# Making the last layer's supports inside the spreading of their input, and loading the first rows first in the stage of weight products

## What was changed

`quantized_support` is removed as a stage. A new stage, `spread_support`, takes the place of the third layer's `spread_into` and of `quantized_support`: it spreads tile by tile, adds, takes the norm's moments of each tile at once and its scales for each pair of tiles, and makes the supports of a pair while the next pair is spread. TensorE's order is: spread the pair's first tile, four transposes for each of the previous pair's two tiles, spread the second tile, four products for each of the previous pair's two tiles. The buffers of normalised and quantised rows hold four tiles instead of two. The support tile is allocated earlier, and the norm stage ahead uses it as scratch instead of a buffer of its own. In `reproject` the load of w_qk moves from SyncE's queue to GpSimd's, GpSimd makes the identities before it loads weights, the first weight's load waits for the first group of rows, and SyncE's second group of rows waits for the first weight.

```diff
@@ -2156,8 +2156,8 @@
                     for h, source in enumerate(parts):
                         sp.dma_start(rows[:, i % 2, s, h], source.rearrange("(i t p) d -> i p t d", t=CH, p=P)[i]).then_inc(rows_in[i], 16)
 
-            sp.dma_start(wqk32, w_qk).then_inc(qk_in, 16)
             load(0)
+            sp.wait_ge(w_in[0], 16)
             load(1)
             for t in range(NT):
                 b = t % 2
@@ -2177,17 +2177,19 @@
 
         @block.gpsimd
         def _(pool):
+            pool.dma_start(wqk32, w_qk).then_inc(qk_in, 16)
+            for t, fill in ((id16, 1.0), (id_up, U_SPLIT)):
+                n = 0 if t is id16 else 2
+                nc.gpsimd.memset(t[:], 0.0).then_inc(ids, 1)
+                pool.wait_ge(ids, n + 1)
+                nc.gpsimd.affine_select(out=t[:], in_=t[:], compare_op=ALU.not_equal, fill=fill, base=0,
+                                        pattern=[[-1, P]], channel_multiplier=1).then_inc(ids, 1)
             for i, U in enumerate(weights):
+                if i == 0:
+                    pool.wait_ge(rows_in[0], 64)
                 if i >= 2:
                     pool.wait_ge(w_low, i - 1)
                 pool.dma_start(w32[:, i % 2].rearrange("p (c n) -> p c n", c=DT), U.rearrange("(c p) n -> p c n", p=P)).then_inc(w_in[i], 16)
-                if i == 0:
-                    for t, fill in ((id16, 1.0), (id_up, U_SPLIT)):
...
@@ -2599,97 +2601,149 @@
-def quantized_support(nc, sem, dims, keep, xs, wq, cols, out_q):
...
+def spread_support(nc, sem, dims, keep, A_T, parts, xs, scale, wq, cols, out_q):
...
+        h, hq = m.sb("h3", [P, 2 * CH, D]), m.sb("hq", [P, 2 * CH, D], BF16)
+        hT, s32 = m.sb("hqT", [P, 2, DT, P], BF16), m.sb("s32", [P, 2, D])
...
+        o_ps, tr_ps, s_ps = [m.ps(f"q_o{i}", [P, D]) for i in range(2)], [m.ps(f"q_tr{i}", [P, DT, P], BF16) for i in range(2)], [
+            m.ps(f"q_s{i}", [P, D]) for i in range(2)]
...
+        @block.tensor
+            def spread(t):
+                if t >= 2:
+                    pe.wait_ge(added, t - 1)
+                for k in range(NT):
+                    for s, part in enumerate(parts):
+                        last = nc.tensor.matmul(o_ps[t % 2][:], A_T(k, t), part[:, k, :], start=(k == 0 and s == 0),
+                                                stop=(k == NT - 1 and s == len(parts) - 1))
+                last.then_inc(mm, 1)
+
+            def turn(t):
+                pe.wait_ge(hq_ready, t + 1)
+                if t >= 2:
+                    pe.wait_ge(hT_ev, t - 1)
+                for c in range(DT):
+                    last = nc.tensor.transpose(tr_ps[t % 2][:, c, :], hq[:, t % (2 * CH), bass.ts(c, P)], keep["ident16"][:])
+                last.then_inc(hq_tr, 1)
+
+            def product(t):
+                pe.wait_ge(hT_ev, t + 1)
+                if t >= 2:
+                    pe.wait_ge(s_ev, t - 1)
+                for c in range(DT):
+                    last = nc.tensor.matmul(s_ps[t % 2][:], hT[:, t % 2, c, :], wq[:, c, :], start=(c == 0), stop=(c == DT - 1))
+                last.then_inc(s_mm, 1)
+
+            for c in range(NCH + 1):
+                for j in range(CH):
+                    if c < NCH:
+                        spread(CH * c + j)
+                    if c:
+                        for t in tiles(c - 1):
+                            (product if j else turn)(t)
 
         @block.scalar
         def _(act):
...
+            def levels(c):
+                act.wait_ge(var_ready, c + 1)
+                nc.scalar.activation(group(rstd, c), group(var, c), ACT.Sqrt).then_inc(rooted, 1)
+                act.wait_ge(scaled, c + 1)
+                for t in tiles(c):
+                    if t >= 2 * CH:
+                        act.wait_ge(hq_ready, t - 2 * CH + 1)
+                    nc.scalar.activation(h[:, t % (2 * CH)], xs[:, t, :], ACT.Relu, bias=nmr[:, t:t + 1],
+                                         scale=rstd[:, t:t + 1]).then_inc(h_ready, 1)
+
+            def turned(t):
+                act.wait_ge(hq_tr, t + 1)
+                if t >= 2:
+                    act.wait_ge(s_mm, t - 1)
+                nc.scalar.activation(hT[:, t % 2], tr_ps[t % 2][:], ACT.Copy).then_inc(hT_ev, 1)
+
+            def supports(t):
+                act.wait_ge(s_mm, t + 1)
+                if t >= 2:
+                    act.wait_ge(sq_ready, t - 1)
+                nc.scalar.activation(s32[:, t % 2], s_ps[t % 2][:], ACT.Relu, scale=cols[:, 1:2]).then_inc(s_ev, 1)
+
+            for c in range(NCH + 1):
+                if c:
+                    for t in tiles(c - 1):
+                        turned(t)
+                    for t in tiles(c - 1):
+                        supports(t)
+                if c < NCH:
+                    levels(c)
 
         @block.vector
         def _(dve):
...
+            def add(t):
+                dve.wait_ge(mm, t + 1)
+                v.scalar_tensor_tensor(out=xs[:, t, :], in0=o_ps[t % 2][:], scalar=scale, in1=xs[:, t, :], op0=ALU.mult,
+                                       op1=ALU.add).then_inc(added, 1)
+                dve.wait_ge(added, t + 1)
+                do(v.bn_stats(stats[:, t, :], xs[:, t, :]))
+                do(v.bn_aggr(mv[:, t, :], stats[:, t, :]))
+
+            def scales(c):
+                r, n, of = group(rstd, c), group(nmr, c), group(var, c)
+                dve.wait_ge(rooted, c + 1)
+                do(v.reciprocal(r, r))
+                do(v.tensor_tensor(n, r, r, ALU.mult))
+                do(v.tensor_tensor(n, n, of, ALU.mult))
+                do(v.tensor_scalar(n, n, -0.5, 1.5, ALU.mult, ALU.add))
+                do(v.tensor_tensor(r, r, n, ALU.mult))
+                v.scalar_tensor_tensor(out=n, in0=group(mv, c)[:, :, 0], scalar=-1.0, in1=r, op0=ALU.mult,
+                                       op1=ALU.mult).then_inc(scaled, 1)
+
+            def quantise(t):
+                a = h[:, t % (2 * CH)]
                 dve.wait_ge(h_ready, t + 1)
...
+                v.tensor_scalar(a, a, cols[:, 0:1], ACT_LEVELS, ALU.mult, ALU.min).then_inc(h_cut, 1)
                 dve.wait_ge(h_cut, t + 1)
...
+                if t >= 2 * CH:
+                    dve.wait_ge(hq_tr, t - 2 * CH + 1)
+                v.tensor_scalar(hq[:, t % (2 * CH)], a, ROUND, -ROUND, ALU.add, ALU.add).then_inc(hq_ready, 1)
+
+            def support(t):
+                dve.wait_ge(s_ev, t + 1)
+                v.tensor_scalar(s32[:, t % 2], s32[:, t % 2], ACT_LEVELS, ROUND, ALU.min, ALU.add).then_inc(s_cut, 1)
+                dve.wait_ge(s_cut, t + 1)
+                v.tensor_scalar(out_q[:, t, :], s32[:, t % 2], -ROUND, None, ALU.add).then_inc(sq_ready, 1)
+
+            for c in range(NCH + 1):
+                if c < NCH:
+                    for t in tiles(c):
+                        add(t)
+                    v.tensor_scalar(group(var, c), group(mv, c)[:, :, 1], LN_EPS, None, ALU.add).then_inc(var_ready, 1)
+                if c:
+                    for t in tiles(c - 1):
+                        support(t)
+                if c < NCH:
+                    scales(c)
+                    for t in tiles(c):
+                        quantise(t)
 
 
 def build(nc, ins, out):
@@ -2752,19 +2806,17 @@
 
         with Memory(nc) as g:
             wq, cols = g.sb("wq", [P, D // P, D], BF16), g.sb("cols", [P, 3])
-            y = g.sb("y", [P, NT, D])
+            y, support = g.sb("y", [P, NT, D]), g.sb("support", [P, NT, D], BF16)
             with Memory(nc) as s:
                 M = s.sb("M", [P, NT, N], F8)
                 term, X = s.sb("n_term", [P, NT, D]), s.sb("n_x", [P, NT, D])
-                x32 = s.sb("n_x32", [P, 8, D])
+                x32 = support[:].bitcast(F32).rearrange("p (t s) d -> p t (s d)", s=2)
                 stage(nc, norms, size, y, term, X, x32, (dram["base"], dram["za"], dram["x1"]), ins["L1_gnn_gamma"],
                       ins["L1_gnn_beta"], (M, dram["M"]), dinv)
                 parts, u = ([a[:].bitcast(F16)[:, :, k * D:(k + 1) * D] for k in range(2)] for a in (X, term))
                 stage(nc, spread_rows, "_l2", size, lambda k, t: M[:, k, bass.ts(t, P)], *parts, *u, dinv_half, (ins, wq, cols))
-                stage(nc, spread_into, "_l2", size, near, u, y, 1.0 / SPLIT)
-
-            support = g.sb("support", [P, NT, D], BF16)
-            stage(nc, quantized_support, size, keep, y, wq, cols, support)
+                stage(nc, spread_support, size, keep, near, u, y, 1.0 / SPLIT, wq, cols, support)
+
             stage(nc, spread_into, "_l3", size, near, (support,), y, cols[:, 2:3], to_dram=out)
```

More of the change, by code:

```diff
@@ L2599, in _ @@
             sp.wait_ge(rows_out, 16 * NT)
-def quantized_support(nc, sem, dims, keep, xs, wq, cols, out_q):
+def spread_support(nc, sem, dims, keep, A_T, parts, xs, scale, wq, cols, out_q):
     N, D, NT = dims
-    DT = D // P
-    ident16 = keep["ident16"]
+    DT, CH = D // P, 2
+    NCH = NT // CH
     with Memory(nc) as m:
```

(32 more changed lines are left out.)

## The program it belongs to

```python
h = jnp.maximum(_layernorm(x, axis=-1), 0.0)
x = x + _L0_gnn_ref(h, adj, ...)          # attention, four dense layers
h = jnp.maximum(_layernorm(x, axis=-1), 0.0)
x = x + _L1_gnn_ref(h, adj, ...)          # two steps: Xf = R @ Xf; Xa = A @ Xa; Z = Z + (Xf @ U1s[s] + Xa @ U2s[s])
h = jnp.maximum(_layernorm(x, axis=-1), 0.0)
x = x + _L2_gnn_ref(h, adj, adj)          # y = adj @ (normalised symmetric adj); y = y @ h
h = jnp.maximum(_layernorm(x, axis=-1), 0.0)
x = x + _L3_gnn_ref(h, adj, ...)

# in _L3_gnn_ref:
x = _act_quant(input, act_alpha, bit)
support = jnp.matmul(x / act_delta, weight_q / wgt_delta)
support = support * act_delta * wgt_delta
support = jax.nn.relu(support)
support_q = _act_quant(support, act_alpha2, bit)
output = jnp.matmul(adj / adj_scaling_factor, support_q / support_delta)
```

## The kernel as it stood

| | before |
|---|---|
| median of 3 runs | 2758.75 us (2755.28 to 2761.65) |
| profiled execution | 2759.07 us, span 2757.2 us |
| TensorE matmuls busy | 1909.8 us, 69% of the span |
| VectorE busy | 1741.7 us, 63% |
| ScalarE busy | 1144.5 us, 42% |
| granted TensorE clock, mean | 0.853 of full speed |

### One profiled run, no edit

One profiled execution on the slowest core, in us unless ns is written; L12 is line 12 of the kernel. 1 busy time (PEld: TensorE's weight loads), 2 busy tenths in 40 slices (PEclk: granted clock), 3 DMA queues, 4 the chain that ended last, 5 costly groups with the idle time before them and its releaser, 6 DMA issues. The chain is left out here.

```text
span 2757.2 us, 34115 instructions
## 1 busy us (share of the span) xinstructions
PE 1909.8 (69%) x12112; PEld 1160.4 (42%) x12112; DVE 1741.7 (63%) x4047; ACT 1144.5 (42%) x1410; POOL 120.6 (4%) x138
## 2 busy tenths in 40 slices
PE   2968888883736789988499874381907270399948
PEld 1648887882313334444244353240505130144423
DVE  4558999884647688861211179999999936721151
ACT  1558898973542235443222152553617130310040
POOL 0000000000000121110000010000000003000000
PEclk9989999995977899999799987695958685699959
DMA  5610101103114100000421212010100006000001
GB/s 183 251 47 24 27 23 34 31 12 119 31 62 172 39 24 24 20 22 18 142 72 66 69 18 45 4 24 0 20 6 16 10 12 256 16 0 1 0 0 61
DMA packets 90493, 137.98 MB, mean 50 GB/s; under 512 B 28664, under 2 KB 58232, under 8 KB 86648
## 3 DMA queue, kind: packets, MB, share of 16 engines
q1 hardware_dynamic: 78688, 122.26, 13.1%
q0 software_dynamic: 7232, 12.59, 2.2%
q10 hardware_dynamic: 4448, 1.57, 0.3%
HBM read 85.41 MB, written 50.99 MB: 49 GB/s over the span
## 5 line engine op out<-in xcount | busy, mean ns | idle before, releaser
L575 PE MATMUL acc<-VB,A 128*128 x2048 | 376.9, 254 | 75.3 <-DVE off L542 73.3
L575 PE MATMUL acc<-VB,off 128*128 x2048 | 375.2, 255 | 0.0
L450 ACT ACTIVATE step<-A,d_step 128x1024 bf16<-128x1024 f32 x256 | 274.9, 1141 | 36.8 <-DVE A L540 35.8
L1268 PE MATMUL xo_ps_s<-xs,yT_hi_s 128*128 128x512 f16 x1024 | 234.2, 388 | 19.0 <-ACT xo_s L1354 12.6
L575 PEld LDWEIGHTS acc<-VB,A 128*128 128x128 bf16 x2048 | 207.1, 101 | 92.3 <-issue 54.0
L1260 PE MATMUL ytr_s<-id_s,y_hi_s 128*128 128x128 f16 x512 | 40.5, 242 | 284.5 <-ACT y_hi_s L1338 284.5
L575 PEld LDWEIGHTS acc<-VB,off 128*128 128x128 bf16 x2048 | 203.5, 99 | 2.9
L1566 DVE SCALAR_TENSOR_TENSOR work_s<-AT,mid_i_s 128x2048 f16<-128x2048 f32 x84 | 192.9, 2346 | 0.0
L1098 PE MATMUL o_ps_l<-n_x,M 128*128 128x512 f16 x512 | 113.6, 386 | 105.7 <-ACTq L1104 105.7
L540 DVE TENSOR_TENSOR A<-step,AT 128x2048 bf16<-128x2048 bf16 x128 | 156.0, 1219 | 31.4 <-ACT step L450 31.4
L1268 PEld LDWEIGHTS xo_ps_s<-xs,yT_hi_s 128*128 128x128 f16 x1024 | 100.9, 100 | 142.9 <-ACT xo_s L1354 15.4
(11 more groups left out here) (384 smaller groups left out, 3573.3 us busy)
## 6 DMA issues: line engine op xcount, KB each, us to landing
adj_rows<-in_adj SPq DMA_DIRECT2D x16, 1024.0 KB, 5.4
adj<-adj_rows SPq DMA_DIRECT2D x16, 512.0 KB, 2.9
A<-s_rows SPq DMA_DIRECT2D x8, 1024.0 KB, 7.0
sym_rows<-adj SPq DMA_DIRECT2D x16, 512.0 KB, 4.5
enc<-num SPq DMA_DIRECT2D x16, 260.0 KB, 4.5
enc_in<-enc SPq DMA_DIRECT2D x16, 260.0 KB, 2.7
A<-in_x SPq DMA_DIRECT2D x1, 4096.0 KB, 16.2
xs<-in_x SPq DMA_DIRECT2D x1, 4096.0 KB, 16.8
```

The costliest lines, as they stand in the source:

```text
L450: nc.scalar.activation(step[:, k % 2, e, :], s_bc[:, b, half * HALF:(half + 1) * HALF], ACT.Sigmoid, bias=keep["d_step"][:, bass.ds(h * NT ...
L575: return nc.tensor.matmul(acc[j][:, g, :], (on, off)[g][:, (2 * i + k) % SLOTS, e, bass.ts(j, P)], VB[:, h % 2, 4 * i + 2 * k + e, g].rear ...
L1268: nc.tensor.matmul(o_ps[:], yT_hi[:, t % 2, k, :], x[:, k, :], start=(k == 0 and s == 0), stop=False)
```

## Forecast, written ahead of the run

The prediction took TensorE to bound the second last spreading. From 2758.75 us it took 57 us, 50 between the last two spreadings and 7 in the weight products' loads: 2701.75, said as 2702 us, between 2691 and 2712.

## Timing with the edit

Change in run time: -2.2%.

| | before | after |
|---|---|---|
| median | 2759.2 us (2755.28 to 2761.65, 4 runs) | 2697.46 us (2696.02 to 2700.37, 4 runs) |
| profiled execution, its span | 2759.07 us, 2757.2 us | 2697.27 us, 2695.1 us |
| TensorE matmuls busy | 1909.8 us, 69% | 1889.8 us, 70% |
| VectorE busy | 1741.7 us, 63% | 1750.6 us, 65% |
| ScalarE busy | 1144.5 us, 42% | 1146.7 us, 43% |

The ratio is 0.9779 with a 95% interval of 0.9762 to 0.9796: 61.7 us less, where 57 had been forecast (2702 us, between 2691 and 2712).

A forecast was written before the change was run, and what follows sets the result against it.

The forecast's parts named there:

- Step 1: Second last spreading: TensorE bounds it, 110.59 of 111 us, VectorE works only 10.38 us, so most supports fit under it.
- Step 2: Second last spreading: TensorE still pays for supports in full, products of 12 tiles (10.3 us) and turns of 14 (3.8), 14.1 us.
- Step 3: Behind that spreading the last pair stays exposed: 8 us additions to quantising, 4.5 turning and products, 3 eviction to barrier, 15.5 us.
- The stretch as a whole: Between second last and last spreading: 79.7 us exposed, less 14.1 inserted work and 15.5 for the last pair, saves 50 us.
- Step 4: Start of the weight products: first rows land 9 us sooner, later second rows give about 2 back, net 7 us saved.
- The feared way to the slower side: Interleaved spreading held at half speed by pair chain or fallen TensorE clock: adds 111 us, ends near 2813; slower 0.03.

## Afterwards

### Why the prediction was right

The forecast was 57 us less; 61.7 were measured (56 to 66 by the interval), inside the range.

**The main cause of the gain** is overlap. Between the last two spreadings (products of adj with all rows, bound by TensorE) stood 79.7 us in which the last layer's supports were made and TensorE, VectorE and ScalarE waited for each other; now that work runs while TensorE spreads, and only the last pair of tiles stands alone, 14.1 us. Part of it is TensorE's clock: among waits it worked at a granted clock of 0.52, beneath the spreading it does the same at 1.00. From one spreading's start to the next its idle time fell from 42.5 to 7.8 us and its busy time from 147.9 to 132.2 us. The change of the supports alone, with the loads as before, made the kernel 53.2 us faster. The very same pair by pair code put in a stage of its own behind the spreading again took 79.7 us, and that kernel was no faster than one with only the loads changed (2751.23 and 2750.04 us): the code is not leaner, its gain comes from where it stands.

**Step 1, the spreading is bound by TensorE and can hide the others' work: right.** VectorE's work in it rose from 10.4 to 52.3 us, ScalarE's from none to 27.2, and TensorE stayed busy for 117.10 of 117.10 us at a granted clock of 1.00. The forecast's spare time (8 us from a pair's last matmul to its quantised rows, against 8.6 us of TensorE work meanwhile) held: in the kernel after the chain takes some 7.3 us, and a pair's last quantised rows are ready at 2530.94 (2530.51 plus 0.43), 1.2 us before TensorE turns them at 2532.12. A matmul there starts every 216 ns. The Trainium skill, TensorE: Matmul & The Clock Gate, section "Wait — 56ns, not 53.3ns?", has 215.7 ns from start to start for 512 columns at 2.4 GHz, and the traces agree: in the old spreading 512 of them took 110.59 us.

**Step 2, TensorE pays for the supports in full, 14.1 us: right.** The spreading with the work inside it takes 125.8 us in the kernel with only the supports changed, the plain spreading 112.1: 13.7 us.

**Step 3, 15.5 us stay exposed: right within 1.4 us.** They were 14.1 to 14.3 in two kernels: a wait of 4.75 us for the last pair's rows behind 1.7 us of products, then turns and products at a falling clock (0.76 on average), eviction, rounding and the barrier.

**The stretch as a whole: 50 us forecast (79.7 less 14.1 less 15.5), 52.1 by the traces.** Of the 2 us, 1.4 are the last pair's chain, which was sized too long, and 0.4 TensorE's inserted work. The traces of before and after alone would have said 50.5 us, for a reason outside the sum: in that one execution the old spreading began at full clock (1.00 in its first 7.2 us) and its 512 matmuls took 110.68 us. Three other executions of the same code took 112.37 us; their first 7.2 us had a clock of 0.76, behind the same 3.6 us of idle time. The new spreading began at the lower clock too (0.81 in its first 8.8 us), so against the one trace the gain looked 1.6 us smaller than it is. The Trainium skill, TensorE: Matmul & The Clock Gate, section "What's actually happening", says that the same kernel has a different number of slow matmuls at its start from run to run, and the traces show the like at the start of a stage inside the kernel: 34 matmuls of the same code stand in the first 7.2 us in one execution and 26 in three others.

**Step 4, the loads: 7 us forecast, 8.1 measured alone (4.4 to 11.0), but not by the forecast's way; that the sum came out is partly luck.** The forecast was: the first rows land 9 us sooner, since second rows and two weights no longer share the traffic with them, and the later second rows give 2 us back. The traces, in us from the stage's first load (one execution each):

| loads | kernel | first transpose | first product with a weight U | third weight's products | last matmul |
|---|---|---|---|---|---|
| old | before | 18.8 | 33.9 | 46.5 | 250.2 |
| old | supports changed alone | 17.1 | 31.8 | 44.4 | 249.3 |
| old | before, wait ahead of the third weight filled | 17.3 | 31.9 | 44.7 | 246.6 |
| new | loads changed alone | 11.6 | 29.4 | 38.9 | 243.2 |
| new | both, supports in a stage of their own | 11.2 | 29.3 | 38.9 | 242.1 |
| new | both, turns and products behind the spreading | 11.6 | 30.2 | 39.7 | 243.3 |
| new | both, as in the change | 10.8 | 29.1 | 38.2 | 240.0 |

By the means the first transpose comes 6.4 us sooner and not 9 (the profile before, from which the 9 were taken, has the latest rows of three). The second rows then cost more than the forecast's 2 us: TensorE now waits 3.52 us for them, and the first product with a weight U comes only 3.0 us sooner. But that is not the path that ends last. The third weight is queued only when the first is rounded, and ScalarE rounds it only after it has taken out the first rows' turns; along this path the sooner rows keep 6.3 us up to the third weight's products, and the second rows' wait only shortens the idle time ahead of these, from 6.91 to 2.62 us.

The rest is TensorE's clock, which the forecast had at nothing. Behind 6.91 and 6.87 us of idle time the next twelve products took 4.85 and 4.17 us from start to start; behind 1.76 to 3.18 us, with the new loads, they take 2.60. With that wait filled by throw-away matmuls in the old kernel they took 2.60 as well. At the stage's last matmul the means are 249.8 us (without the filled wait) and 242.2, 7.6 us apart. The pair of traces before and after, the two ends of the scatter, would have said 10.2.

That the first rows land sooner is shown for holding back all the other loads at once. The Trainium skill, Trainium Kernel Development and Optimization, section "Key Constraints", says that loads from SyncE's, ScalarE's and GpSimd's queues run on the same 16 DMA engines and interleave; the traces agree, as the first rows landed later while four other megabytes were under way.

**The feared way to the slower side did not come.** That was a spreading held at half speed, by the pairs' chain or by a fallen clock, and a time near 2813 us. Short switches between spreading, transposes and products left no idle time ahead of any of them, and behind its first 8.8 us the clock was granted in full (1.00).

**Where the rest of 61.7 lies:** 53.2 and 8.1 for the parts alone are 61.3; 0.4 us is within the scatter of the medians.

**What stays open:** of the 52.1 us, 45.3 were also had with all turns and products behind the spreading, so interleaving TensorE's own work brought 6.8 us of that stretch (4.0 by the medians, whose intervals overlap). Of the 45.3, some 15.9 are TensorE's own matmuls at a higher clock (granted 0.90 in the stretch left instead of 0.52); how the other 29.4 divide between hidden scales and quantising, and turns and products made by pairs instead of tile by tile, no run tells apart. The new code in a stage of its own has its turns and products by pairs too and took 79.7 us, but its scales and quantising go pair by pair there as well; the old stage with the grouping alone changed was not tried. Nor was the second rows' own delay tried alone.

### What to carry to other kernels

A stage in which three engines wait for each other in turn is worth moving beneath a neighbouring stage that one engine bounds; price it as the whole exposed stretch, less the bounding engine's inserted work at the speed that it has there, less the last group's chain (79.7 - 13.7 - 14.1 us here, for 52.1 measured). Its idle time alone would be too low a price (42.5 us here), since among waits the engine may also work slower. Before crediting new code with such a gain, run it unhidden: here that version was worth nothing. Most of the gain may need no interleaving on the bounding engine at all: keeping the quantised rows of all tiles and making the products afterwards gave 56.6 of the 61.7 us, the loads' part within both. Where a first load is to land sooner, follow what waits for it up to the wait that ends last; here that was not the next load but the third weight, queued only once the first was rounded.

### What the runs showed of the hardware

- The same code, behind the same 3.6 us of idle time, began its spreading at a granted clock of 1.00 in one execution and 0.76 in three others, which is 1.7 us in a stage of 111 (110.68 and 112.37). One trace is not enough to size a term to a microsecond.
- A wait costs more than its own length on TensorE: behind 6.91 us of idle time the next twelve 512 wide matmuls took 4.85 us from start to start; behind 0.91 or 2.62 us they took 2.60.
- In the old stage of supports TensorE waited 1.54 us in each 3.85 us, and its granted clock was 0.50 over 58.5 us. With turns and products by pairs behind the spreading it waited 0.82 us in each 3.17 us, and the clock was 0.95 over 22.8 us. No run changed the waits alone.
- One stage's time from its first load to its last matmul scattered by 3.3 us between four executions of the same code (240.0 to 243.3 us).
